# Attention pairs in runs: scores and maxima over three bank pairs, then totals, weighing products, row of maxima and projections

### What is the reference?

```python
q = einsum('bsd,hdk->bhsk', x, w_q); k = einsum(..., w_k); v = einsum(..., w_v)
scores = einsum('bhqk,bhmk->bhqm', q, k) * scale
weights = softmax(scores, axis=-1)               # over 512 keys (A), 589 keys (E)
z = einsum('bhqm,bhmk->bhqk', weights, v)        # then heads joined
out = z @ w_o
```

### Which lines change?

Score and maximum tiles take turns on three bank pairs (0 and 1, 2 and 3, 6 and 7). Totals and the row of maxima share bank 5, weighing has bank 4, the output projection bank 3, key and query projections banks 6 and 7. In a pair TensorE does all scores and maxima first, then the total of the pair before, all weighing products, the row of maxima of the next pair, and the projections of the pair after it. ScalarE and VectorE follow that order; on VectorE both reciprocals and the normalisation of the pair before come after all maxima. The waits are adapted to it.

```diff
+        SCORE_AT = {"A": (0, 2, 0, 6), "E": (0, 2, 0, 6, 2)}
+        MAX_AT = {"A": (6, 2, 0, 2), "E": (6, 2, 0, 6)}
+        SUM, Z, OUT, NEXT_K, NEXT_Q = 5, 4, 3, 6, 7
...
                 def max_rows(p):
...
                     if p >= 2:
                         pe.wait_ge(s["recip"], past(s["recip"]) + 2 * (p - 1))
                     for q in range(TT):
-                        ins = pe.transpose(ps[:, 3, tok[q]], ...)
+                        ins = pe.transpose(ps[:, SUM, tok[q]], ...)
                     ins.then_inc(s["mt"], 1)
...
                 def score(p, k):
...
-                    if nk * p + k >= 1:
-                        pe.wait_ge(s["prob"], past(s["prob"]) + nk * p + k)
+                    elif k == 1:
+                        if p == 0 and stage == "A" and b:
+                            pe.wait_ge(att["E"]["resid"], past(att["E"]["resid"]))
+                    elif k == 2:
+                        pe.wait_ge(s["prob"], past(s["prob"]) + nk * p + 1)
+                    elif p + 1 < PAIRS:
+                        await_count(pe, s["negmax"], TT * (p + 1) + k - 2 - max0)
...
# TensorE, per pair
-                    score(p, 0)
-                    if ahead:
-                        max_tile(p + 1, 0)
-                    if p >= 1:
-                        for k in range(nk - 2, nk):
-                            weigh(p - 1, k)
-                        if nk == TT:
-                            total(p - 1)
-                    score(p, 1)
...
-                    weigh(p, 0)
-                    score(p, 2)
...
-                    weigh(p, 1)
-                    score(p, 3)
...
-                    if more:
-                        project_k(p + 2)
-                        project_q(p + 2)
-                    if ahead:
-                        max_rows(p + 1)
+                    score(p, 0)
+                    score(p, 1)
+                    if p == 0 and nk == TT:
+                        small_heads_kv(b)
+                    maximum(p, 0)
+                    score(p, 2)
+                    maximum(p, 1)
+                    score(p, 3)
+                    maximum(p, 2)
+                    if nk > TT:
+                        score(p, 4)
+                    maximum(p, 3)
+                    if nk > TT and p + 1 < PAIRS:
+                        ctx_maxes(s, p + 1, 0)
+                    if p >= 1:
+                        total(p - 1)
+                    for k in range(nk):
+                        weigh(p, k)
+                    if p + 1 < PAIRS:
+                        max_rows(p + 1)
...
+                    if p + 2 < PAIRS:
+                        project_k(p + 2)
+                        project_q(p + 2)
...
                 for c in range(NC - 2):
                     project_chunk(c)
-                for k in range(2 if nk == TT else 3, nk):
-                    weigh(last, k)
-                total(last)
                 project_chunk(NC - 2)
+                total(PAIRS - 1)
...
# VectorE, per pair (the layer norm pieces of A stand before maximum(p, 0))
-                    if ahead:
-                        max_tile(p + 1, 0)
...
-                    if p >= 1 and nk == TT:
-                        reciprocal(p - 1, 0)
...
+                    maximum(p, 0)
                     if p == 0 and nk == TT:
                         small_heads_kv(b)
+                    for q in range(1, TT):
+                        maximum(p, q)
+                    if nk > TT and p + 1 < PAIRS:
+                        ctx_maxes(s, p + 1, 0)
+                        all_keys_max(s, p + 1)
                     if p >= 1:
-                        reciprocal(p - 1, 0 if nk > TT else 1)
...
+                        reciprocal(p - 1, 0)
+                        reciprocal(p - 1, 1)
                         normalise(p - 1)
...
# ScalarE, per pair
-                    prob(p, 0)
-                    if p >= 1:
-                        keep_z(p - 1)
-                    for k in range(1, nk):
+                    for k in range(nk):
                         prob(p, k)
+                    keep_z(p)
+                    if p + 1 < PAIRS:
+                        max_rows(p + 1)
...
```

More of the change, by code:

```diff
@@ L584, in head_project, with head_max @@
                 mm3(ps[:, bank, :], cols(w, slice(P * p, P * p + P)), XT).then_inc(h["qk_mm"], 1)
-            def head_max(h, q):
+            def head_max(h, q, at=6):
                 if q >= 1:
@@ L589, in head_max @@
                 for hh, r in enumerate(heads):
-                    ins = mm(ps[:, 6 + hh, :], qh[0][r, tok[q]], kh[0][r, 0:T])
+                    ins = mm(ps[:, at + hh, :], qh[0][r, tok[q]], kh[0][r, 0:T])
                 ins.then_inc(h["max"], 1)
@@ L620, in begin_attention @@
                 pe.wait_ge(s["v_dve"], past(s["v_dve"]) + nk)
-                ctx_maxes(s, 0)
+                ctx_maxes(s, 0, 4)
                 pe.wait_ge(s["qk_lo"], past(s["qk_lo"]) + 4)
@@ L624, in begin_attention, with ctx_maxes @@
                 head_rows(s, 3)
-            def ctx_maxes(s, p):
+            def ctx_maxes(s, p, at):
                 if p >= 1:
-                    pe.wait_ge(s["qk_lo"], past(s["qk_lo"]) + 2 * p + 2)
+                    pe.wait_ge(s["negmax"], past(s["negmax"]) + TT * p + 3)
                 for q in range(TT):
                     for hh, r in enumerate(heads):
-                        ins = mm(ps[:, 4 + hh, CPAD * q:CPAD * q + CPAD], qh[p % 3][r, tok[q]], ctx_kh[r, CTX_K * p:CTX_K * p + CPAD])
+                        ins = mm(ps[:, at + hh, CPAD * q:CPAD * q + CPAD], qh[p % 3][r, tok[q]], ctx_kh[r, CTX_K * p:CTX_K * p + CPAD])
                 ins.then_inc(s["cmax"], 1)
@@ L639, in project_k, with bank_free @@
                 def project_k(p):
[L640 to L645, removed]
-                def project_q(p):
-                    await_count(pe, s["qk_lo"], 2 * p - qk0 if p > 2 else 0)
-                    mm3(ps[:, 4, :], cols(wq, slice(P * p, P * p + P)), XT).then_inc(s["qk_mm"], 1)
+                    mm3(ps[:, NEXT_K, :], cols(wk, slice(P * p, P * p + P)), XT).then_inc(s["qk_mm"], 1)
+                def project_q(p):
+                    mm3(ps[:, NEXT_Q, :], cols(wq, slice(P * p, P * p + P)), XT).then_inc(s["qk_mm"], 1)
+                def bank_free(p, q):
+                    if q == 3 and nk == TT:
+                        await_count(pe, s["negmax"], TT * (p + 1) + 2 - max0)
+                    elif q >= 1:
+                        pe.wait_ge(s["prob"], past(s["prob"]) + nk * p + q + 1)
                 def max_tile(p, q):
-                    n = TT * p + q
+                    n, at = TT * p + q, MAX_AT[stage][q]
                     if q == 0:
-                        await_count(pe, s["qk_hi"], 2 * p + 2 - qk0)
-                    await_count(pe, s["negmax"], n - max0)
+                        await_count(pe, s["qk_lo"], 2 * p + 2 - qk0)
+                    bank_free(p - 1, q)
+                    if q >= 1:
+                        await_count(pe, s["negmax"], n - max0 - 1)
                     for hh, r in enumerate(heads):
-                        ins = mm(ps[:, 6 + hh, :], qh[p % 3][r, tok[q]], kh[p % 3][r, 0:T])
+                        ins = mm(ps[:, at + hh, :], qh[p % 3][r, tok[q]], kh[p % 3][r, 0:T])
                     ins.then_inc(s["max"], 1)
@@ L664, in max_rows @@
                     for q in range(TT):
-                        ins = pe.transpose(ps[:, 3, tok[q]], minus_max[:, q].rearrange("p hh c -> p (hh c)"), ident[:])
+                        ins = pe.transpose(ps[:, SUM, tok[q]], minus_max[:, q].rearrange("p hh c -> p (hh c)"), ident[:])
                     ins.then_inc(s["mt"], 1)
@@ L671, in score @@
                 def score(p, k):
-                    i, n = p % 3, rows[k]
+                    i, n, at = p % 3, rows[k], SCORE_AT[stage][k]
                     hi, lo = key_cols(kh, ctx_kh, p, k), key_cols(kl, ctx_kl, p, k)
@@ L675, in score @@
                         await_count(pe, s["qk_lo"], 2 * p + 2 - qk0)
-                    if nk * p + k >= 1:
-                        pe.wait_ge(s["prob"], past(s["prob"]) + nk * p + k)
+                    elif k == 1:
[5 more added lines that the diff above has]
+                        await_count(pe, s["negmax"], TT * (p + 1) + k - 2 - max0)
+                    elif begin_next:
+                        pe.wait_ge(h["negmax"], past(h["negmax"]) + k - 2)
+                    elif k == 4:
+                        pe.wait_ge(s["prob"], past(s["prob"]) + nk * p + 2)
                     for m, (key_part, query_part) in enumerate(((hi, qh), (hi, ql), (lo, qh))):
                         for hh, r in enumerate(heads):
-                            mm(ps[0:n, hh, :], key_part[r], query_part[i][r], start=m == 0, stop=False)
+                            mm(ps[0:n, at + hh, :], key_part[r], query_part[i][r], start=m == 0, stop=False)
                     if k == 0:
@@ L683, in score @@
                     for hh, r in enumerate(heads):
```

(107 more changed lines are left out.)

34 lines of the change are left out of this document (1 added, 33 removed).

### What did one profiled run look like?

How to read it: one execution, slowest core, us unless ns; L and a number is a source line. 1 busy time by engine, 2 the same in 40 slices (tenths; PEclk the granted TensorE clock), 3 DMA queues, 4 the chain that set the end, 5 groups by cost and what they waited for, 6 DMA issues and landing times.

```text
span 1788.8 us, 24249 instructions
## 1 busy us (share of the span) xinstructions
PE 1617.5 (90%) x9231; PEld 963.0 (54%) x9231; DVE 1358.6 (76%) x2211; ACT 808.2 (45%) x1363; POOL 839.6 (47%) x526
## 2 busy tenths in 40 slices
PE   5998999999997887999998888899999888799988
PEld 3446746445446645544645654644554664464455
DVE  5886586885986698788696688878778568968844
ACT  4542383444542375444443447444454145724421
POOL 0663362664664344366465234356556432526630
PEclk8999968999999999999999999999999999999999
DMA  8000220010000220001000220000100022000000
GB/s 345 20 1 8 89 57 14 1 71 13 1 1 25 83 47 1 20 1 71 12 1 1 83 47 24 20 1 1 71 13 1 0 83 59 13 7 1 1 1 7
DMA packets 32355, 58.93 MB, mean 33 GB/s; under 512 B 20284, under 2 KB 25968, under 8 KB 29680
## 3 DMA queue, kind: packets, MB, share of 16 engines
q1 hardware_dynamic: 32240, 57.39, 9.6%
HBM read 45.84 MB, written 11.53 MB: 32 GB/s over the span
## 4 chain that ended last, share of the span: by engine, by line
PE 66%; DVE 21%; ACT 6%; issue 3%; POOL 1%; DMA 1%; SPq 0%; DVEq 0%; ACTq 0%
PE ps L551 62%; DVE negm L1561 3%; ACT arena L1170 3%; DVE over_sum L1340 2%; DVE minus_max L1332 2%; PE ps L665 1%; PE ps L854 1%; DVE arena L1345 1%; DVE arena L1510 1%; DVE arena L1434 1%; DVE x L1466 1%; ACT arena L1084 1%; DVE arena L1500 1%; DVE negm L1431 1%; DVE keyl L1270 1%
## 5 line engine op out<-in xcount | busy, mean ns | idle before, releaser
L468 POOL TENSOR_TENSOR arena<-arena 128x1024 f32<-128x1024 f32 x224 | 546.2, 2438 | 478.9 <-ACT arena L1084 460.8
L551 PE MATMUL ps<-arena_r 64*128 64x512 f32 (+3 forms) x2744 | 539.2, 428 | 15.8 <-ACT arena L1170 5.5
L1084 ACT ACTIVATE arena<-ps 128x1024 f32<-128x1024 f32 (+1 forms) x288 | 295.0, 1024 | 360.6 <-PE ps L551 360.6
L551 PEld LDWEIGHTS ps<-arena_r 64*128 64x128 f32 (+2 forms) x2744 | 256.6, 186 | 302.5 <-ACT arena L1084 116.4
L1332 DVE TENSOR_REDUCE minus_max<-ps 128x2 f32<-128x1024 f32 x224 | 269.8, 1204 | 116.1 <-PE ps L551 116.0
L551 PE MATMUL ps<-arena 128*64 128x512 f32 (+1 forms) x1152 | 295.2, 609 | 0.0
L1340 DVE RECIPROCAL over_sum<-ps 128x256 f32<-128x256 f32 x128 | 222.0, 1743 | 88.7 <-PE ps L551 88.2
L1170 ACT ACTIVATE arena<-ps,negm 128x512 f32<-128x512 f32 x256 | 174.4, 704 | 71.8 <-DVE negm L1561 70.8
L1561 DVE TENSOR_REDUCE negm<-ps 128x1 f32<-128x512 f32 x256 | 165.7, 681 | 21.9 <-PE ps L551 21.8
L521 POOL TENSOR_TENSOR arena<-arena,ident 128x512 f32<-128x512 f32 x64 | 81.7, 1276 | 178.1 <-ACT arena L1170 145.5
L551 PEld LDWEIGHTS ps<-arena 128*64 128x64 f32 (+1 forms) x1152 | 65.2, 135 | 119.4 <-issue 118.3
(11 more groups left out here) (222 smaller groups left out, 2280.6 us busy)
## 6 DMA issues: line engine op xcount, KB each, us to landing
att_w<-w_scratch SPq DMA_DIRECT2D x7, 3072.0 KB, 10.3
arena_r<-q_scratch SPq DMA_DIRECT2D x16, 256.0 KB
arena_r<-k_scratch SPq DMA_DIRECT2D x32, 128.0 KB
w_scratch<-arena SPq DMA_DIRECT2D x1, 3072.0 KB, 12.2
w_scratch<-att_w SPq DMA_DIRECT2D x1, 3072.0 KB, 10.8
att_wo<-woA_dram SPq DMA_DIRECT2D x4, 512.0 KB, 3.3
att_wo<-woE_dram SPq DMA_DIRECT2D x4, 512.0 KB, 11.5
q_scratch<-arena SPq DMA_DIRECT2D x8, 192.0 KB, 2.7
```

Source lines behind the costliest of these rows:

```text
L468: nc.gpsimd.tensor_tensor(acc[p % 2][0:r], first[0:r], pt[(nk * p + k) % SLOTS][0:r], ALU.add).then_inc(s["padd"], 1)
L551: return pe.matmul(out, lhsT, rhs, start=start, stop=stop, skip_group_check=True)
L1084: nc.scalar.activation(pt[i % SLOTS][0:n].rearrange("p (hh t) -> p hh t", hh=2), ps[0:n, 0:2, :], ACT.Exp).then_inc(s["prob"], 1)
```

### How long did it take before?

| | |
|---|---|
| median of 3 runs | 1794.02 us (1791.13 to 1798.36) |
| profiled execution, its own time | 1790.08 us |
| its span | 1788.8 us |
| PE busy | 1617.5 us (90%) |
| DVE busy | 1358.6 us (76%) |
| ACT busy | 808.2 us (45%) |
| POOL busy | 839.6 us (47%) |
| mean granted TensorE clock | 0.976 of full speed |
| chain that ended last | PE 66%, DVE 21%, ACT 6%, issue 3% |

### What was expected?

A new serial chain through VectorE's reductions and reciprocals was taken to bound the pairs: 1794 + 15 + 26 - 6 + 6 = about 1834 us, taken as 1832, 8 in 10 within 1806 to 1854.

### Did it help?

Change in run time: +2.5%.

| | before | with the change |
|---|---|---|
| median | 1796.19 us (4 runs) | 1842.16 us (4 runs, 1833.35 to 1846.94) |
| ratio to before | | 1.0254, 95% interval [1.0205, 1.0302] |
| span of the profiled execution | 1788.8 us | 1845.6 us |
| PE busy | 1617.5 us (90%) | 1614.4 us (87%) |
| mean granted TensorE clock | 0.976 | 0.960 |

The kernel became 2.5% slower. The profiled execution of the changed kernel is the slowest of its four, that of the kernel before the fastest of its four, so the spans differ by 56.8 us and the medians by 46. Four lines of the page of the changed kernel: the chain by engine and by line, then the reductions (L1325) and reciprocals (L1333) that answer to the earlier trace rows.

A forecast was written before the change was run, and what follows sets the result against it.

The forecast's parts named there:

- main step: Row-of-maxima transposes share the totals' bank, so wait for both reciprocals of the pair before, now behind all four maximum reductions.
- What bound A before: Stage A: a score waits for the exponential before it, partly setting the pace of the 12.41 us pair.
- the tie: Score tiles share one bank pair, so scores wait for exponentials; rotating over three bank pairs removes this.
- the grouped weighing: Weighing products grouped on TensorE: claimed to save some switching, no separate size given.
- The 11.7 us: Stage A: where TensorE's own work would end a pair without the tie and with grouped weighing.
- The chain of A: Stage A: reductions, reciprocals, transposes, projections in series take 13.0 us against 12.41; +0.6 for some 24 pairs, +15 us.
- The chain of E: Stage E: same chain plus context reduction and joining of maxima, about 15.8 us against 14.86; some 27 pairs, +26 us.
- E as a whole: Stage E: longer serial chain, +0.95 us for some 27 pairs, +26 us in all.
- The layer norm pieces in A: Stage A: layer norm work now stands before the first reduction, on the chain; perhaps +6 us.
- The first pairs: First pairs have no reciprocals to wait for and should gain, about 6 us in all.
- The four terms: Added to 1794 us: A pairs +15, E pairs +26, first pairs -6, layer norm in A +6.

### Why was the prediction right?

The prediction was 1832 us with a range of 1806 to 1854; the kernel took 1842.16 us. Its main step held: the cause of the slowdown is that TensorE waits, once a pair, for VectorE's reciprocals of the pair before. The row of maxima is transposed into the bank that the reciprocals still read, and they now stand behind four maximum reductions. The trace of the changed kernel has 47 such waits, 60.7 us in all, about 0.86 us each in A and 1.7 in E, and the spans differ by 56.8 us. With the row transposed into bank 0, which is idle at that moment, and the order of the matmuls as changed, the kernel took 1776.14 us; with the shared bank but the projections moved ahead of the row, 1786.11 us. Both are faster than the kernel before (1796 us), so neither the run of scores and maxima nor VectorE's amount of work is what costs.

The terms behind the number fared less well. The times of a pair below are those between the transposes of the row of maxima in two successive pairs. "Steady" are the six intervals from the second to the last pair of a stage in each of four batches, 24 in A and 24 in E; "last" are the three from E's last pair to the first row of the next batch. All are of the profiled executions.

- **What bound A before.** The prediction read a wait for ScalarE ahead of a score as what in part set the pace, since all score tiles used one bank pair, and took TensorE's dense work to end an A pair after about 11.7 us without it. With the row's wait gone the pair took 12.02 us against 12.41 before, and an E pair 14.32 against 14.83, so there is a gain, of 0.4 to 0.5 us a pair. The reason given for it is hardly borne out. In the kernel before, the weight load sat idle for 0.81 us ahead of the score at 92.47, which waited for an exponential, but just as long ahead of the score at 90.11, which waited for nothing:

```profile
90.11 0.53 PEld L551 LDWEIGHTS ps<-arena_r 64*128 64x128 f32 x6 [0.81 <-issue]
```

```profile
89.15 1.03 PE L551 MATMUL ps<-arena,ones 128*64 128x512 f32 x4
90.11 0.97 PE L551 MATMUL ps<-arena_r 64*128 64x512 f32 x6
...
91.47 1.08 PE L551 MATMUL ps<-arena 128*64 128x512 f32 x4
92.47 0.96 PE L551 MATMUL ps<-arena_r 64*128 64x512 f32 x6
```

  The matmuls of the score follow the four weighing matmuls after 1.00 us (92.47 - 91.47) with the wait and after 0.96 us (90.11 - 89.15) without it. Over the whole trace the medians are 1.01 us (132 places with the wait) and 0.96 us (84 without). So the tie cost TensorE about 0.05 us each time, and it stood there twice in this pair. More of the gain lies in the other thing the prediction named, the grouped weighing. The 20 weighing and summing matmuls, counted to the start of what follows, took 4.73 us of the pair before (2.72 + 1.00 + 1.01, between scores) and 4.45 us in one run (93.01 to 97.46) with the row in bank 0:

```profile
93.01 1.08 PE L554 MATMUL ps<-arena,ones 128*64 128x512 f32 x4
93.92 3.60 PE L554 MATMUL ps<-arena 128*64 128x512 f32 x16
97.46 0.66 PE L669 MATMUL ps<-ident,minus_max 128*128 128x128 f32 x4
```

  The 11.7 us was too low by 0.3, probably for the short stops that remain in the run of scores and maxima, where weight loads still sit idle for 0.17 to 0.40 us at each tile that waits for its bank; no run tries this apart. Without the new wait the change gains about 1.1% of the kernel, 20 us; the wait and what follows from it cost 66 us.
- **The chain of A.** Forecast: first reduction at 2.3 us, reductions to 7.4, reciprocals to 10.9, then 2.04 for transposes and projections, 13.0 in all, +0.6 for 24 pairs, +15 us. Measured from the first score of the pair at 89.94: first reduction at 2.4, the reductions done at 7.6, the reciprocals at 10.8, the next pair at 12.93. That is 0.5 us a pair, and 9.6 us over the steady intervals of A.
- **The chain of E.** Forecast 15.8 us a pair, +26 us. Measured 16.07 without clock loss, that is +1.24 for each of 24 intervals, 29.8 us. The joining of the two maxima took about 2.13 us where 1.84 was taken.
- **The mis-sized term: E as a whole.** Against +26 us it cost 41.6 us in the steady intervals and 5.6 more in the last ones. What the prediction left out is the clock: behind waits of 1.7 us TensorE was at times granted 1.2 GHz for some 3.3 us, and such a pair took 17.6 us. In the profiled execution nine of 24 steady intervals were such, 1.5 us each, and one was short by 1.8; together 12 us (397.7 less 24 times 16.07). Two of the three last intervals had it too (16.8 us against 15.3). With the wait filled by matmuls that nothing reads, no such pair was left, and the steady part fell to 384.0 us. The Trainium skill, "TensorE: Matmul & The Clock Gate", section "What's actually happening", says that the clock is gated by how busy the array has been lately; by that rule a new idle stretch on TensorE has a second price, and the trace agrees.
- **The layer norm pieces in A, forecast as +6 us on the chain.** This step failed. They now run largely in time in which VectorE has nothing to do ahead of the first reduction (0.72 us in one such pair, beside a piece of 0.33), and the A pairs with them take at most 13.3 us, the others 12.9. In the kernel before it was they that stretched pairs, to 13.0 and 13.5 us. Over 24 intervals they cost about 3.7 us before (301.5 less 24 times 12.41) and about 1 us after.
- **The first pairs, forecast as -6 us.** They gave nothing that shows: all that is outside the steady and last intervals took 1087.9 us in both kernels.

The four terms and 1794 us add up to 1835, not to the 1834 of the prediction, which then took 1832. Against the 56.8 us between the two profiled executions, the terms give 41: A was forecast about 11 us too dear, E about 21 us too cheap, and a gain of 6 us was counted that is not there. That the total came within 10 us of the median is in part luck, as these errors partly cancel and the medians differ by 46 us only.

### What carries over to other kernels?

When two results share a bank, the sharing is a wait: before grouping the work of one engine, follow what the other engine must finish before the shared bank comes free, and add up that whole chain once a period. Here four reductions and two reciprocals, harmless when spread over the pair, became the period when they were put one behind the other. Such a wait can be cured without undoing the order: by a bank that is idle at that moment (1776.14 us), or by putting independent work, here the projections, in front of it (1786.11 us). And before calling an idle weight load a loss, compare the starts of the matmuls with those of a place that waits for nothing.

### What did the runs show of the hardware that was not expected?

- The granted clock fell to half behind some of the E waits, after TensorE had been idle for only 1.73 us in an otherwise dense pair. Of the 23 such waits, 12 were followed by a low stretch; what decides which is not shown. In A, with 0.86 us idle, no low stretch falls in a steady pair. The low stretches number 29 in the changed kernel's record and 12 before, 15 with the E waits filled, 14 with the row in bank 0 and 20 with the projections first.
- A VectorE operation on 8 elements a partition, the joining of the two maxima, took 2.10 to 2.15 us beside GpSimd's additions. In the changed kernel it began between two of them once, and took 0.17 us (as did the first one of each batch, ahead of the pairs); its VectorE and GpSimd timelines:

```profile
396.95 0.17 DVE L1305 TENSOR_TENSOR minus_max<-minus_max,ctx_max 128x8 f32<-128x8 f32 x1
```

```profile
391.66 4.90 POOL L471 TENSOR_TENSOR arena<-arena 128x1024 f32<-128x1024 f32 x2 [6.19 <-ACT arena L1078]
397.00 4.87 POOL L471 TENSOR_TENSOR arena<-arena 128x1024 f32<-128x1024 f32 x2 [0.44 <-POOL arena L471]
```

  The E pair with the short one lasted 14.30 us (386.44 to 400.74) instead of 16.07, and its transposes waited for no reciprocal: an operation of 8 elements lay on the chain that set the period. With the row in bank 0 it also took 0.18 us once, and that pair took 14.31 us like the others. The Trainium skill, "SBUF — State Buffer", section "Terms", says that VectorE and GpSimd take a shared port pair in turn and that the one that comes second is blocked for the whole instruction; the two durations fit that.
